# Gate logits of the layer stage: f16 parts turned by a DMA transpose in place of TensorE transposes and f32 products

**Trace summary.** How to read it: one execution, slowest core, us unless ns; L and a number is a source line. 1 busy time by engine, 2 the same in 40 slices (tenths; PEclk the granted TensorE clock), 3 DMA queues, 4 the chain that set the end, 5 groups by cost and what they waited for, 6 DMA issues and landing times. The chain is left out here.

```text
span 2939.4 us, 45369 instructions
## 1 busy us (share of the span) xinstructions
PE 2664.1 (91%) x12914; PEld 1384.3 (47%) x12914; DVE 2270.8 (77%) x5011; ACT 1475.1 (50%) x2392; POOL 859.7 (29%) x968
## 2 busy tenths in 40 slices
PE   8679746569999999999999999999999999949997
PEld 7667312224444444444444444444444444424443
DVE  7899789767877777777777778777777777737885
ACT  4425644365556655555566655566555555511110
POOL 5500076411222222222222222222222222214454
PEclk6579867779999999999999999999999999979999
DMA  5598478611111111111111111111111111139997
GB/s 187 205 363 327 176 244 272 227 35 37 55 51 54 50 54 54 46 54 50 54 54 50 49 50 48 42 43 38 42 41 39 40 38 38 33 127 301 286 285 198
DMA packets 227053, 325.66 MB, mean 111 GB/s; under 512 B 125900, under 2 KB 126322, under 8 KB 225585
## 3 DMA queue, kind: packets, MB, share of 16 engines
q1 hardware_dynamic: 191088, 233.94, 24.9%
q0 software_dynamic: 35904, 91.03, 9.3%
HBM read 158.19 MB, written 164.01 MB: 110 GB/s over the span
## 5 line engine op out<-in xcount | busy, mean ns | idle before, releaser
L1194 PE MATMUL l_ps_out<-weights,l_f_hi 128*128 128x512 f16 x5056 | 1504.9, 379 | 0.0
L1194 PE MATMUL l_ps_out<-weights,l_f_lo 128*128 128x512 f16 x2528 | 958.6, 379 | 0.0
L1194 PEld LDWEIGHTS l_ps_out<-weights,l_f_hi 128*128 128x128 f16 x5056 | 495.0, 98 | 562.2 <-issue 1.1
L1245 ACT ACTIVATE work<-l_ps_agg,g_mid 128x512 f32<-128x512 f32 x316 | 201.1, 694 | 541.1 <-PE l_ps_agg L1186 541.1
L1194 PEld LDWEIGHTS l_ps_out<-weights,l_f_lo 128*128 128x128 f16 x2528 | 247.5, 98 | 298.7 <-issue 0.8
L1153 POOL TENSOR_SCALAR l_ve<-l_mv 128x1 f32<-128x1 f32 x79 | 34.9, 442 | 1196.0 <-DVE l_mv L1430 1196.0
L1271 ACT CAST l_f_hi<-work 128x1024 f16<-128x1024 f32 x158 | 166.8, 1056 | 255.1 <-DVE work L1326 255.1
L1579 PE MATMUL x_ps_y<-x_w_hi,x_hT 128*128 128x512 f16 x768 | 239.0, 384 | 23.7 <-issue 10.0
L1402 DVE SCALAR_TENSOR_TENSOR l_f_lo<-weights,l_f_hi 128x512 f16<-128x512 f32 x79 | 54.7, 692 | 203.7 <-ACT l_f_hi L1298 203.7
L897 PE MATMUL e_ps<-e_normal,e_weight 128*128 128x512 f32 x196 | 115.2, 752 | 98.2 <-issue 69.3
L1259 ACT ACTIVATE l_side<-l_ps_agg,g_mid 128x512 f16<-128x512 f32 x316 | 202.6, 708 | 0.0
(11 more groups left out here) (295 smaller groups left out, 4383.6 us busy)
## 6 DMA issues: line engine op xcount, KB each, us to landing
slot_dram<-s_cleared SPq DMA_DIRECT2D x8, 6144.0 KB, 36.3
part_dram<-e_part SPq DMA_DIRECT2D x98, 256.0 KB, 4.4
x_x<-slot_dram SPq DMA_DIRECT2D x96, 256.0 KB, 4.2
n_x<-in_x SPq DMA_DIRECT2D x80, 256.0 KB, 3.1
work<-in_x SPq DMA_DIRECT2D x79, 256.0 KB, 2.5
out<-weights SPq DMA_DIRECT2D x79, 256.0 KB, 2.0
g_expert_w<-in_expert_w SPq DMA_DIRECT2D x16, 1024.0 KB
weights<-in_spline_w SPq DMA_DIRECT2D x8, 1024.0 KB, 24.7
```

Of the source, the lines that this page charges most:

```text
L1194: mm = pe.matmul(ps_out[b][:, :], lhs[b][:, f, cols], split_rows(c, rhs, ch, f), start=first and f == fs[0] and ch == 0 and part == 0, sto ...
L1245: done = act.activation(y[g][:, j, :], flat(ps_agg[b]), ACT.Abs, bias=c.mid[:, 2 * g + j:2 * g + j + 1], scale=20.0)
```

**Timings so far.**

| | before |
|---|---|
| median of three runs | 2944.9 us (2940.21 to 2947.96) |
| the profiled execution's own time | 2941.24 us |
| its span | 2939.4 us |
| TensorE busy (share of span) | 2664.1 us (91%) |
| VectorE busy | 2270.8 us (77%) |
| ScalarE busy | 1475.1 us (50%) |
| GpSimd busy | 859.7 us (29%) |
| products of the layer stage, `l_ps_out`, with high parts from `weights` | 1504.9 us, 379 ns each |
| in the window 1500 to 2000 us: TensorE, VectorE, ScalarE busy | 500.00, 392.86, 297.95 us |
| in that window: TensorE's granted clock, DMA share | 1.00, 0.14 |

**Task.**

```python
def _L0_gnn_ref(h, W, a, base_w, spline_w, edge_index):
    ...
    agg = jax.ops.segment_sum(att[:, None] * h[col], row, num_segments=N_NODES)
    basis = _b_splines(agg, grid)                      # 8 cubic functions
    return jax.nn.silu(agg) @ base_w.T + jnp.einsum('nip,oip->no', basis, spline_w)

def _L0_ffn_ref(x, switch_w, switch_b, expert_w, expert_b):
    ...
    logits = xf @ switch_w.T + switch_b                # 512 -> 16
    probs = jax.nn.softmax(logits, axis=-1)
    route_probs = jnp.max(probs, axis=-1)
    routes = jnp.argmax(probs, axis=-1)
    pos = jnp.take_along_axis(jnp.cumsum(oh, axis=0), routes[:, None], axis=1)[:, 0] - 1
    keep = pos < capacity
    ...
    out = jnp.where(keep[:, None], gathered, xf) * route_probs[:, None]

x = x + _L0_gnn_ref(_layernorm(x, axis=-1), ...)
x = x + _L0_ffn_ref(_layernorm(x, axis=-1)[None], ...)[0]
```

**Patch.** The f16 parts of the normalized tile are made earlier in the step (high part in ScalarE's second half, low part in VectorE's second half), and SyncE turns them with a DMA transpose within SBUF, 128 x 1024 f16 into 128 x 8 x 128. The gate weights are scaled by a power of two and split into high and low f16 parts once before the loop, side by side in 32 columns. TensorE makes the logits in eight f16 products: four with the high part of the tile against both parts of the weights, four with the low part against the high part and zeros. VectorE adds the two groups of 16 columns, unscaled, to the bias. TensorE's four transposes into PSUM, ScalarE's copy of them and the f32 logits go. TensorE makes a tile's logits in the first half of the step after the one at whose end it made them before, and the small operations of the logits, route and seat move from the first to the second half of VectorE's step.

```diff
         side = pair("side", [P, 2, D], F16)
         h2 = pair("h2", [P, D])
         parts = [v[:, 1, :].bitcast(F16) for v in both]
-        h2T = m.sb("h2T", [P, CH, P])
+        hT = pair("hT", [P, 2 * CH, P], F16)
+        gate, gate_first = m.sb("gate", [P, CH, 2, NEXP], F16), m.sb("gate_first", [P, CH, 2, NEXP], F16)
+        tops, topT, bits, gate_scale, gate_unscale = (
+            m.sb("tops", [P, 1]), m.sb("topT", [1, 1]), m.sb("bits", [P, 1]), m.sb("gate_scale", [P, 1]), m.sb("gate_unscale", [P, 1]))
+        part_logit = pair("part_logit", [P, NEXP])
...
         ps_out = [m.ps(f"ps_out{b}", [P, D]) for b in range(2)]
-        ps_h2 = m.ps("ps_h2", [P, CH, P])
-        ps_logit = [m.ps(f"ps_logit{b}", [P, NEXP]) for b in range(2)]
+        ps_top = m.ps("ps_top", [P, P])
+        ps_logit = [m.ps(f"ps_logit{b}", [P, 2 * NEXP]) for b in range(2)]
         ps_pos = m.ps("ps_pos", [P, NEXP])
...
                 if ok(0):
                     sp.wait_ge(x1_ready, past(i - 1))
                     sp.dma_start(xt[b][:, :], row_of(x_t, i)).then_inc(x_loaded[b], 16)
+                if ok(-2):
+                    sp.wait_ge(logit_done, past(i - 3))
+                    sp.nop(nofuse=True)
+                    sp.wait_ge(h_lo_ready, i - 1)
+                    sp.nop(nofuse=True)
+                    sp.dma_start_transpose(hT[b][:, :, :], parts[(r - 2) % R]).then_inc(turned[b], 16)
                 if ok(-3):
                     q = (b - 3) % 2
                     sp.wait_ge(out0_ready, i - 2)
...
-                    if g == 1 and ok(-2):
-                        pe.wait_ge(h2_ready, i - 1)
-                        pe.wait_ge(h2T_copied, past(i - 2))
-                        for ch in range(CH):
-                            t = pe.transpose(ps_h2[:, ch, :], h2[b][:, ch * P:(ch + 1) * P], c.ident[:, :])
-                        t.then_inc(h2T_ready, 1)
+                    if g == 0 and ok(-3):
+                        q, turn = slot2(k, r, -3)
+                        pe.wait_ge(turned[q], 16 * (turn + 1))
+                        pe.wait_ge(logit_ready, past(i - 4))
+                        for part in range(2):
+                            for ch in range(CH):
+                                t = pe.matmul(ps_logit[q][:, :], hT[q][:, CH * part + ch, :], (gate, gate_first)[part][:, ch, :, :],
+                                              start=part == 0 and ch == 0, stop=part == 1 and ch == CH - 1)
+                        t.then_inc(logit_done, 1)
+                    if g == 0 and ok(-4):
+                        pe.wait_ge(route_ready, i - 3)
+                        pe.wait_ge(earlier_ready, i - 3)
+                        pe.wait_ge(pos_ready, past(i - 4))
+                        pe.matmul(ps_pos[:, :], tri[:, :], route[b][:, :], start=True, stop=False)
+                        pe.matmul(ps_pos[:, :], ones[:, :], earlier[b][:, :], start=False, stop=True).then_inc(counted, 1)
                     if ok(0):
                         pe.wait_ge(sided_ready, 2 * i + g + 1)
                         products(b, (HB + 2 * g, HB + 2 * g + 1), False, False)
-                if ok(-3):
-                    q = (b + 1) % 2
-                    pe.wait_ge(route_ready, i - 2)
-                    pe.wait_ge(earlier_ready, i - 2)
-                    pe.wait_ge(pos_ready, past(i - 3))
-                    pe.matmul(ps_pos[:, :], tri[:, :], route[q][:, :], start=True, stop=False)
-                    pe.matmul(ps_pos[:, :], ones[:, :], earlier[q][:, :], start=False, stop=True).then_inc(counted, 1)
                 if ok(0):
                     pe.wait_ge(zlo_ready, i + 1)
                     products(b, (NB,), False, True)
-                if ok(-2):
-                    pe.wait_ge(h2T_copied, i - 1)
-                    pe.wait_ge(logit_ready, past(i - 3))
-                    for ch in range(CH):
-                        t = pe.matmul(ps_logit[b][:, :], h2T[:, ch, :], c.gate_w[:, ch, :], start=ch == 0, stop=ch == CH - 1)
-                    t.then_inc(logit_done, 1)
-
-            pe.wait_ge(c.gate_loaded, 32)
+            pe.wait_ge(gate_step, 1)
+            pe.transpose(ps_top[0:1, 0:P], tops[:, :], c.ident[:, :]).then_inc(gate_row, 1)
+            pe.wait_ge(gate_step, 2)
+            pe.matmul(ps_top[:, 0:1], c.ones[0:1, :], topT[:, :], start=True, stop=True).then_inc(gate_all, 1)
+            pe.wait_ge(gate_ready, 1)
             steps(pe, step)
 
...
                     n = 2 * i + 2 + g
                     if ok(2):
                         far(n + 2, i + 2, b, g)
+                    if g == 1 and ok(-2):
+                        act.wait_ge(h2_ready, i - 1)
+                        act.activation(parts[(r - 2) % R][:, 0:D], h2[b][:, :], ACT.Copy, scale=1024.0).then_inc(h_hi_ready, 1)
...
-                    if g == 0 and ok(-3):
+                    if g == 1 and ok(-3):
...
-                    if g == 1 and ok(-2):
-                        act.wait_ge(h2_ready, i - 1)
-                        act.activation(parts[(r - 2) % R][:, 0:D], h2[b][:, :], ACT.Copy, scale=1024.0).then_inc(h_hi_ready, 1)
-                        act.wait_ge(h2T_ready, i - 1)
-                        act.wait_ge(logit_done, past(i - 2))
-                        act.copy(h2T[:, :, :], ps_h2[:, :, :]).then_inc(h2T_copied, 1)
...
-                    if g == 0 and ok(-3):
+                    if g == 1 and ok(-3):
                         dve.wait_ge(logit_done, i - 2)
                         dve.wait_ge(ex_ready, past(i - 4))
-                        dve.tensor_tensor(logit[q][:, :], ps_logit[q][:, :], c.gate_b[:, :], ALU.add).then_inc(logit_ready, 1)
-                    if g == 0 and ok(-4):
+                        dve.wait_ge(logit_ready, past(i - 4))
+                        dve.scalar_tensor_tensor(part_logit[q][:, :], ps_logit[q][:, 0:NEXP], gate_unscale[:, :], c.gate_b[:, :],
+                                                 ALU.mult, ALU.add).then_inc(part_ready, 1)
+                        dve.wait_ge(part_ready, i - 2)
+                        dve.scalar_tensor_tensor(logit[q][:, :], ps_logit[q][:, NEXP:2 * NEXP], gate_unscale[:, :], part_logit[q][:, :],
+                                                 ALU.mult, ALU.add).then_inc(logit_ready, 1)
+                    if g == 1 and ok(-4):
                         dve.wait_ge(counted, i - 3)
...
-                    if g == 0 and ok(-4):
+                    if g == 1 and ok(-2):
+                        dve.wait_ge(h_hi_ready, i - 1)
+                        dve.scalar_tensor_tensor(parts[r2][:, D:2 * D], h2[b][:, :], 1024.0, parts[r2][:, 0:D],
+                                                 ALU.mult, ALU.subtract).then_inc(h_lo_ready, 1)
...
-                        dve.wait_ge(h2T_ready, past(i - 3))
...
                         dve.bn_stats(stats[q][:, :], both[r1][:, 0, :]).then_inc(bn_done, 1)
-                    if g == 0 and ok(-3):
-
-                        dve.wait_ge(h_hi_ready, i - 2)
-                        dve.scalar_tensor_tensor(parts[r3][:, D:2 * D], h2[q][:, :], 1024.0, parts[r3][:, 0:D],
-                                                 ALU.mult, ALU.subtract).then_inc(h_lo_ready, 1)
+                    if g == 1 and ok(-3):
...
+            def gate_scales():
+                dve.tensor_reduce(tops[:, :], c.gate_w[:, :, :], AX.XY, ALU.max, apply_absolute_value=True).then_inc(gate_step, 1)
+                dve.memset(gate_first[:, :, 1, :], 0.0)
+                dve.wait_ge(gate_row, 1)
+                dve.tensor_reduce(topT[:, :], ps_top[0:1, 0:P], AX.X, ALU.max).then_inc(gate_step, 1)
+                dve.wait_ge(gate_all, 1)
+                dve.tensor_scalar(bits[:, :], ps_top[:, 0:1], 1e-30, None, ALU.max).then_inc(gate_step, 1)
+                dve.wait_ge(gate_step, 3)
+                dve.tensor_scalar(bits[:, :].bitcast(I32), bits[:, :].bitcast(I32), 0x7F800000, None, ALU.bitwise_and).then_inc(gate_step, 1)
+                dve.wait_ge(gate_step, 4)
+                dve.tensor_scalar(gate_unscale[:, :], bits[:, :], 2.0 ** -23, None, ALU.mult)
+                dve.reciprocal(gate_scale[:, :], bits[:, :]).then_inc(gate_step, 1)
+                dve.wait_ge(gate_step, 5)
+                dve.tensor_scalar(gate_scale[:, :], gate_scale[:, :], 2.0 ** 13, None, ALU.mult).then_inc(gate_step, 1)
+                dve.wait_ge(gate_step, 6)
+                dve.tensor_scalar(gate[:, :, 0, :], c.gate_w[:, :, :], gate_scale[:, :], None, ALU.mult).then_inc(gate_step, 1)
+                dve.wait_ge(gate_step, 7)
+                dve.tensor_copy(gate_first[:, :, 0, :], gate[:, :, 0, :])
+                dve.scalar_tensor_tensor(gate[:, :, 1, :], c.gate_w[:, :, :], gate_scale[:, :], gate[:, :, 0, :],
+                                         ALU.mult, ALU.subtract).then_inc(gate_ready, 1)
+
+            gate_scales()
```

(6 more changed lines are left out.)

**After the run.** The edit saved 2.8% of the run time.

The changed kernel takes 2858.48 us (median of four runs, 2857.68 to 2865.31) against 2944.8 us for the kernel before (four runs, 2940.21 to 2947.96). The ratio is 0.9716, with a 95% interval of 0.970 to 0.9732: 86 us less. In a second set on one chip it was 2860.17 against 2943.74 us, ratio 0.9718 (0.9695 to 0.9741).

What follows compares the result with a forecast made beforehand. The prediction took TensorE's gapless queue to bound the layer stage: a net 0.93 us a tile, 73 us over 79 tiles, comes off and 8 us of fixed costs are added, 2944.9 - 73 + 8 = 2880 us, 80% range 2864 to 2908 us.

Steps and rivals of the forecast that it cites:

- What bounds the stage: Layer stage: TensorE sets the pace, its queue without a gap, period about 25 us, 79 tiles; VectorE gains about 0.2 us.
- What is removed: TensorE, per tile: four f32 transposes of the normalized tile, 0.43 us, and eight f32 logits passes, 0.80 us, together 1.23 us.
- What is added: TensorE, per tile: eight f16 products with 32 columns, 0.03 to 0.05 us each, so 0.3 us.
- The new wait: TensorE waiting for the transposed parts: 14 us available against 7.3 us (at most 9.4) to land; no stall expected.
- The fixed costs: Layer stage: gate-weight scale chain 1 us, mostly hidden; at the end, last tile's transpose about 6 us, longer pipeline 1 us.

**Why the prediction was wrong.**

The direction and the mechanism held; the size did not. The prediction was 2880 us with a range of 2864 to 2908 us, and the kernel takes 2858.5 us. The gain is 86 us where 65 were forecast.

**The main cause of the gain.** In the layer stage TensorE's queue is full, and the change takes work out of it: four f32 transposes a tile, and eight passes of the f32 logits, for eight small f16 products. With the four transposes a tile alone put back in the changed kernel, the stretch from the first to the last 128x512 product of the stage grows by 33.7 us; with eight f32 passes of the size of the old logits alone by 64.0 us; with both by 97.7 us, and the kernel then takes 1.0059 of the time of the kernel before. With the f16 products doubled it grows by 15.2 us. 33.7 + 64.0 - 15.2 = 82.5 us, and the traces before and after differ by 82.7 us over that stretch (1977.9 and 1895.1 us). Nothing is left there for the new order, for ScalarE's copy or for waits.

**What bounds the stage** (TensorE's queue has no gap): right. It is busy for 500.00 of 500 us before and after. VectorE became 0.4 us busier in a step, and not 0.2 (392.86 of 500 us at a period of 25.08 us before, 418.93 at 24.00 after), and TensorE did not wait for it.

**What is removed** (0.43 + 0.80 us a tile): right, and short by one term. The transposes of the gathered rows came right behind the f32 logits and held 0.47 us; behind f16 products they hold 0.43 us. In the kernel with the f32 passes put back they are at 0.47 us again. That is 3 us over 76 tiles. The prediction multiplied by 79 tiles where 76 or 77 lie between the first and the last product, which takes some 2 us back.

**What is added** ("0.03 to 0.05 us for each of the eight, so 0.3 us"): this step failed. The eight hold 0.21 us, 0.026 us each, and sixteen hold 0.40 us. The prediction had read 0.03 us from the bf16 product of the route, which has 16 columns, and had then gone upward for the 32 columns. Here they cost the same: 0.025 us for the bf16 products with 16 columns (1517.46 to 1517.51 for the two) and for the f16 ones with 32. The difference is 0.09 us a tile, 7 us in all. In "Back-to-back issue gap" of its page "TensorE: Matmul & The Clock Gate" the Trainium skill gives an issue floor of about 25 ns for 1 to 64 columns; the trace agrees, with 0.025 to 0.026 us at 32 columns.

**The new wait** (14 us of room for a transpose that lands in 7.3 us, no stall): right in its conclusion. There were 14.3 us from issue to use, and it lands in 2.8 us. With every tile turned twice in a row, 5.6 us, first to last product stays at 1895.1 us (1895.16 with two, 1895.12 with one). The 7.3 us came from the expert stage, which moves 290 GB/s and reads from DRAM; here it is 59 GB/s and the source is SBUF. Which of the two makes the difference was not separated. The 7.3 us was also a thin figure: that trace has a landing time for 16 of the 96 transposes of the expert stage, and in the seven traces of changed kernels, which leave that stage as it was, the median is 4.7 to 5.7 us.

**The fixed costs** (1 us at the start, 7 us at the end): this step failed too. The scale chain for the gate weights costs nothing: first load to first product takes 23.07 us after and 23.09 us before. The chain ends at 603.9 us, and TensorE turns the first gathered rows at 605.4 us. At the end 2.1 us come back, not 7. The prediction charged the last tile's transpose with about 6 us and did not take off what it stands in for: f32 transposes, ScalarE's copy and f32 logits, on the same chain and at half clock there (granted clock 0.50 from 2604 to 2610 us). The last tile shows it, from its normalization on VectorE to the end of its logits on TensorE, first before, then after:

```profile
2603.60 0.55 DVE L1411 TENSOR_SCALAR l_h<-work,l_mv,l_rstd 128x512 f32<-128x512 f32 x1 [0.17 <-POOL l_rstd L1155]
...
2605.99 1.89 PE L1232 MATMUL l_ps_logit<-g_gate_w,l_h2T 128*128 128x16 f32 x8 [0.61 <-ACT l_h2T L1304]
```

```profile
2525.46 0.55 DVE L1428 TENSOR_SCALAR l_h<-work,l_mv,l_rstd 128x512 f32<-128x512 f32 x1 [2.29 <-POOL l_rstd L1161]
...
2530.42 0.27 PE L1227 MATMUL l_ps_logit<-l_gate_first,l_hT 128*128 128x32 f16 x4
```

That is 4.3 us before and 5.2 us after: the new way is 0.9 us longer, with the transpose of 2.8 us in it. The other half of the 2.1 us was not taken apart. The two fixed terms together are 6 us too large.

In the stage the gain is 82.7 - 2.1 = 80.7 us, where 73 - 8 = 65 us had been forecast. The wrong terms leaned the same way, 10 us in the loop (7 + 3 - 2 us from above, and 2 us of rounding: the transposes hold 0.437 us and not 0.43, and 79 x 0.93 was taken as 73) and 6 us outside. By themselves they bring the time to 2944.8 - 80.7 = 2864.1 us, just on the lower end of the range (2864 us), and not under it. A further 3 to 6 us lie between 80.7 us and the medians (86 us in one set, 84 us in the other), and only they put the time clearly below the range. They are of the size by which the unchanged stages shift from one execution to the next: in two traces of the same changed kernel the layer stage began 4.8 us apart, and what follows it took 316.6 and 313.8 us. That they are only this was not tested further.

**What to carry to other kernels.**

Where one engine's queue is full without a gap, price an instruction by the distance between the starts of neighbours in the timeline, multiply by the number of tiles, and take the number as it stands: a cautious rounding of each term in the same direction adds up to a miss. When a serial piece is replaced at the end of a stage, subtract the piece that goes before charging the new one. Look for a transfer's latency in a stage with a like load on the DMA engines and the same kind of source, and see how many transfers the figure rests on: here 7.3 us from another stage stood against 2.8 us.

**What the runs showed of the hardware beyond what was expected.**

An f16 product of 128x128 weights with 32 columns takes TensorE's queue 0.025 us in a row of sixteen, as the bf16 ones with 16 columns do (1517.46 to 1517.48 and 1517.51), while one pass of an f32 product with 16 columns takes 0.10 us (0.81 us for eight). Four f32 transposes of 128x128 hold 0.43 to 0.44 us behind f16 products and 0.47 us behind f32 passes. A DMA transpose of 128 x 1024 f16 within SBUF lands 2.7 to 4.0 us after its issue, 2.8 us in the median, and 79 of them beside gathers, stores and loads did not move the product rate (24 products in 5.18 us before and after).
